# Attention terms of a graph kernel: left terms summed along rows on VectorE in place of transposes and products on TensorE

**Profiler page.** One profiled execution on the slowest core, in us unless ns is written; L12 is line 12 of the kernel. 1 busy time (PEld: TensorE's weight loads), 2 busy tenths in 40 slices (PEclk: granted clock), 3 DMA queues, 4 the chain that ended last, 5 costly groups with the idle time before them and its releaser, 6 DMA issues.

```text
span 1190.1 us, 21890 instructions
## 1 busy us (share of the span) xinstructions
PE 1098.1 (92%) x8459; PEld 848.8 (71%) x8459; DVE 673.2 (57%) x2020; ACT 402.7 (34%) x860; POOL 364.1 (31%) x550
## 2 busy tenths in 40 slices
PE   0589999999999999999999999999999999999980
PEld 0355665667888886667888888676677677989960
DVE  7967568893454657521455452355544656455566
ACT  2645665537555622121121221222222322211124
POOL 7830011001000006752111113575556112465210
PEclk9999999999999999999999999999999999999995
DMA  4210010007789645434445533343334220122003
GB/s 162 91 47 18 19 26 19 19 10 174 176 171 221 155 109 166 140 102 132 163 151 165 181 113 115 93 133 98 107 103 125 90 85 23 50 57 61 24 10 110
DMA packets 114248, 119.54 MB, mean 100 GB/s; under 512 B 55016, under 2 KB 92771, under 8 KB 114126
## 3 DMA queue, kind: packets, MB, share of 16 engines
q1 hardware_dynamic: 94844, 77.59, 23.5%
q0 software_dynamic: 12032, 27.45, 8.1%
q10 hardware_dynamic: 7262, 13.04, 3.2%
HBM read 65.31 MB, written 35.50 MB: 85 GB/s over the span
## 4 chain that ended last, share of the span: by engine, by line
PE 83%; DVE 9%; ACT 3%; POOL 3%; issue 1%; DMA 1%; SPq 0%; DVEq 0%; ACTq 0%; POOLq 0%
PE ps L628 22%; PE ps L587 16%; PE ps L2263 10%; PE ps L1015 8%; PE ps L986 4%; PE ps L2305 3%; PE ps L1119 3%; PE ps L1121 3%; PE ps L1043 2%; PE ps L1145 2%; PE ps L1125 2%; PE ps L1123 2%; PE ps L1028 1%; POOL st L919 1%; POOL CT L1885 1%
## 5 line engine op out<-in xcount | busy, mean ns | idle before, releaser
L628 PE MATMUL ps<-big,pairB 128*128 128x250 fp8e4 (+1 forms) x2600 | 285.7, 267 | 1.4 <-DMA pairB<-xin 1.2
L628 PEld LDWEIGHTS ps<-big,pairB 128*128 128x128 f16 x2600 | 246.3, 98 | 31.7 <-DMA pairB<-xin 1.5
L2263 PE MATMUL ps<-pairA,adj 125*125 125x512 f16 x625 | 190.7, 388 | 0.2 <-ACT adj L2194 0.2
L919 POOL TENSOR_TENSOR st<-st,mhalf 125x1 f32<-125x1 f32 x100 | 63.2, 632 | 327.6 <-DVE st L1594 326.1
L587 PE MATMUL ps<-adj,pairB 125*128 125x250 fp8e4 (+1 forms) x1300 | 146.3, 267 | 1.2 <-DVE pairB L1656 1.2
L587 PEld LDWEIGHTS ps<-adj,pairB 125*128 125x128 f16 x1300 | 123.3, 99 | 15.6 <-DVE pairB L1656 1.5
L2194 ACT ACTIVATE adj<-ps 125x450 fp8e4<-125x450 f32 (+6 forms) x191 | 97.4, 518 | 94.1 <-PE ps L2305 81.8
L2263 PEld LDWEIGHTS ps<-pairA,adj 125*125 125x125 fp8e4 x625 | 79.8, 140 | 38.7 <-issue 2.7
L1015 PE MATMUL ps<-pairA,adj 125*125 125x512 f16 x450 | 98.4, 379 | 0.0
L1015 PEld LDWEIGHTS ps<-pairA,adj 125*125 125x125 fp8e4 x450 | 61.5, 137 | 35.3
L587 PE MATMUL ps<-adj,pairA 125*128 125x250 fp8e4 (+1 forms) x800 | 83.7, 265 | 0.0
(11 more groups left out here) (346 smaller groups left out, 1818.1 us busy)
## 6 DMA issues: line engine op xcount, KB each, us to landing
t_adjTp<-big SPq DMA_DIRECT2D x25, 416.0 KB, 3.7
big<-t_adjTp ACTq DMA_DIRECT2D x25, 416.0 KB, 4.6
pairB<-xin SPq DMA_DIRECT2D x98, 64.0 KB, 2.0
t_pairs<-pairA SPq DMA_DIRECT2D x50, 112.0 KB
t_xh<-work SPq DMA_DIRECT2D x13, 256.0 KB
pairB<-in_x SPq DMA_DIRECT2D x5, 640.0 KB, 9.8
t_h0p<-pairB SPq DMA_DIRECT2D x5, 640.0 KB, 2.9
work<-t_xh SPq DMA_DIRECT2D x25, 128.0 KB, 3.0
```

Source lines behind the costliest of these rows:

```text
L628: last = pe.matmul(out, half_pair(k, m, b)[:, FEAT * part + 128 * c:FEAT * part + 128 * (c + 1)], slots[:, s:s + n, m, 0:P, b], start=star ...
L919: g.tensor_tensor(st[:, 9:10], st[:, 8:9], k.mhalf[:, 0:1], ALU.pow).then_inc(S[rstd], 1)
L2263: last = pe.matmul(k.ps[0:P, 6 + t % 2, :], k.adj[:, j, PITCH * i:PITCH * i + P], k.pairA[:, j, :], start=(j == 0), stop=(j == TILES - 1))
```

**Starting point.**

| what | value |
|---|---|
| median of 3 runs | 1194.7 us (1194.62 to 1198.71) |
| the profiled execution | 1191.72 us, its span 1190.1 us |
| TensorE busy | 1098.1 us (92%) |
| VectorE busy | 673.2 us (57%) |
| ScalarE busy | 402.7 us (34%) |
| GpSimd busy | 364.1 us (31%) |
| mean granted TensorE clock | 0.982 |
| last search begins | 1152.47 us into the span |

**Reference program.**

```python
h = jnp.maximum(_layernorm(x), 0.0)                 # before layer 2
x = x + relu(layer_norm(gcn_conv(h)))               # layer 2
h = jnp.maximum(_layernorm(x), 0.0)                 # before layer 3
xt = (h @ weight).reshape(-1, 4, 64)                # layer 3: 4 heads of 64
alpha_l = einsum('ehd,hd->eh', xt[row], attn_l)     # the left terms, 4 numbers an edge
alpha_r = einsum('ehd,hd->eh', xt[col], attn_r)     # the right terms
alpha = softmax(leaky_relu(alpha_l + alpha_r, 0.01), axis=1)
tmp = einsum('nh,nhd->nd', alpha[:n], xt[col[:n]])
x = x + tile(tmp, 4)
```

**Change tried.** The four left terms of tiles 1 to 24 are no longer made on TensorE. Instead:

- VectorE spreads each of the four columns of `Wz` over a diagonal (`wide_columns`, two instructions of 512 numbers), TensorE sums these down with a matrix of ones (`wide`, at pair 0, u = 30), and ScalarE copies the result, so that each head's vector stands in every partition (`head_rows_out`, six copies).
- For tile `i`, VectorE multiplies `h` with each head's vector and sums along the row (`dot`, four instructions with an accumulated output, whose products go to PSUM and are not read). The dots of tile i-1 stand inside `norm_c(i)`, between its two scalings; those of tile 24 stand behind the loop.
- `h` is only centred, not scaled. The second `moments` goes: the skip's instruction sums the row as it writes it, one instruction turns the sum into minus the mean, and ScalarE squares the centred row with an accumulated output (`centre_x`). The deviations are made for 15 and for 9 tiles at once (`variances` on VectorE, `deviations_of` on GpSimd), and `halves` multiplies `left` with them.
- `turn_h` and `dense_z` stay for tile 0 alone. The four searches in the loop stand at u = 12 and 36 in place of 4 and 28. Behind the loop there are 43 spare products in place of 25, and VectorE's `verdict` on the vote stands behind the last `halves`, in front of `pick(4)`. For tile 24 ScalarE squares first and makes `h` second.
- `POOL_HEADS` is 0, so that `weigh` on GpSimd and `sum_heads` on ScalarE issue nothing but waits.

```diff
-    FINDS = [(10, 4), (10, 28), (11, 4), (11, 28)]
+    FINDS = [(10, 12), (10, 36), (11, 12), (11, 36)]
+        def deviations_of(part):
+            a, b = max(PARTS[part][0], 1), PARTS[part][1]
+            pool.wait_ge(*after("varied", part + 1))
+            g.tensor_tensor(deviations[:, a:b], spread[:, a:b], k.mhalf[:, a:b], ALU.pow).then_inc(LATE["rooted"][0], 1)
...
-            deviation(i, k.st2[i % 2], C, "var2", "rstd2", "nmr2")
+            if i == 0:
+                deviation(i, k.st2[i % 2], C, "var2", "rstd2", "nmr2")
...
+        def wide():
+            pe.wait_ge(*after("columns", 1))
+            pe.wait_ge(G["read"], TILES)
+            for c in range(KC):
+                last = pe.matmul(k.ps[0:P, 6 * c, :], k.ones[:, :], columns_wide[:, c, :, :].rearrange("f h n -> f (h n)"), start=True, stop=True)
...
-                if u == 14 and p >= 2:
-                    turn_h(2 * p - 3)
-                if u == 20 and p >= 2:
-                    dense_z(2 * p - 3)
+                if p == 0 and u == 30:
+                    wide()
...
-                if u == 40 and p >= 1:
-                    turn_h(2 * p - 2)
-                if u == 46 and p >= 1:
-                    dense_z(2 * p - 2)
+                if u == 40 and p == 1:
+                    turn_h(0)
+                if u == 46 and p == 1:
+                    dense_z(0)
...
         keep_warm(12)
-        turn_h(TILES - 2)
-        dense_z(TILES - 2)
         ballots()
-        keep_warm(8)
-        turn_h(TILES - 1)
-        dense_z(TILES - 1)
-        keep_warm(5)
+        keep_warm(31)
...
+        def centre_x(i):
+            act.wait_ge(C["var2"], i + 1)
...
+            if i < TILES - 1:
+                s.activation(k.ho[i % 2][:, :], k.x3[:, i, :], ACT.Relu, bias=k.st2[i % 2][:, 7:8]).then_inc(C["h"], 1)
...
+            s.activation(squares, k.x3[:, i, :], ACT.Square, bias=k.st2[i % 2][:, 7:8],
+                         accum_out=spread[:, i:i + 1]).then_inc(LATE["squared"][0], 1)
+            if i == TILES - 1:
+                s.activation(k.ho[i % 2][:, :], k.x3[:, i, :], ACT.Relu, bias=k.st2[i % 2][:, 7:8]).then_inc(C["h"], 1)
...
+            own.link(v.tensor_tensor(left[:, :, first:b], left[:, :, first:b],
+                                     deviations[:, first:b].unsqueeze(1).to_broadcast([P, HEADS, b - first]), ALU.mult))
...
+        def dot(i, heads):
+
+            dve.wait_ge(C["h"], i + 1)
...
+            for h in heads:
+                last = stt(out=products[h], in0=k.ho[i % 2], scalar=1.0, in1=head_rows[h], op0=ALU.mult, op1=ALU.mult,
+                           accum_out=left[:, h, i:i + 1])
...
             own.link(stt(out=c, in0=c, scalar=st[:, 7:8], in1=k.gamma[:, :], op0=ALU.add, op1=ALU.mult))
+            if i >= 2:
+                dot(i - 1, range(HEADS - pool_heads(i - 1)))
             dve.wait_ge(C["rstd"], i + 1)
...
-            moments(i, C, k.st2[i % 2], k.x3[:, tile, :], "var2")
+            v.tensor_scalar(st2[:, 7:8], st2[:, 6:7], -1.0 / FEAT, None, ALU.mult).then_inc(C["var2"], 1)
...
+        variances(1)
+        dot(TILES - 1, range(HEADS))
+        halves(*PARTS[1])
         dve.wait_ge(T["found"], 5)
         verdict()
-        halves(*PARTS[1])
         pick(4, 7)
```

More of the change, by code:

```diff
@@ L711, in main @@
     most = big_f[:, 1840:1840 + TILES]
+    squares, summed = (k.W1[0:P, n, :] for n in range(KC))
+    products = [k.ps[0:P, 6 * (h % 2), FEAT * (h // 2):FEAT * (h // 2 + 1)] for h in range(HEADS)]
+    head_pair = k.W2[0:P, :, :].rearrange("p h f -> p (h f)").rearrange("p (h f) -> p h f", h=2)
+    head_rows = [k.b1, k.b2, head_pair[:, 0, :], head_pair[:, 1, :]]
+    weighted = [k.far_rows[0:P, :, :].rearrange("p k s -> p (k s)"), big_f[:, 2824:2824 + FEAT]]
+    columns_wide = k.big[:, 0:KC * HEADS * 512].bitcast(F32).rearrange("f (c h n) -> f c h n", c=KC, h=HEADS)
+    spread, deviations = k.rsB, k.rsD
+    LATE = {"columns": (A["x"], TILES), "wide": (A["product"], TILES), "rows": (A["hi"], TILES), "dotted": (B["x"], TILES),
+            "weighted": (B["rstd"], TILES), "squared": (A["copied"], NP), "varied": (A["lo"], TILES), "rooted": (B["nmr"], TILES)}
     one_hot = k.CT_all[:, :, :].rearrange("p t c -> p (t c)")[:, 0:1563].bitcast(BF16)[:, 0:NODES]
@@ L743, in h_of, with after, pool_heads, summed_until @@
         return xbuf[i // 2 % 2][1][0:P, FEAT * (i % 2):FEAT * (i % 2 + 1)]
+    def after(name, n):
+        sem, before = LATE[name]
+        return sem, before + n
+    def pool_heads(i):
+        return POOL_HEADS if 1 <= i < TILES - 1 else 0
+    def summed_until(i):
+        return 1 + sum(pool_heads(n) for n in range(i + 1))
     def turns(i, rounds):
@@ L1146, in dense_c @@
             last.then_inc(C["product"], 1)
+        def wide():
[3 more added lines that the diff above has]
+                last = pe.matmul(k.ps[0:P, 6 * c, :], k.ones[:, :], columns_wide[:, c, :, :].rearrange("f h n -> f (h n)"), start=True, stop=True)
+            last.then_inc(LATE["wide"][0], 1)
         def turn_h(i):
             pe.wait_ge(C["h"], i + 1)
-            if i >= 2:
-                pe.wait_ge(C["turned_out"], i - 1)
+            pe.wait_ge(*after("rows", 1))
             for c in range(KC):
@@ L1359, in split_s, with head_rows_out, sum_heads @@
             s.activation(k.pairB[:, GRU_ORDER[i], 0:FEAT], k.ho[i % 2][:, :], ACT.Copy).then_inc(G["hi"], 1)
+        def head_rows_out():
+            act.wait_ge(*after("wide", 1))
+            for c in range(KC):
+                part = slice(128 * c, 128 * (c + 1))
+                s.copy(k.b1[:, part], k.ps[0:P, 6 * c, 0:128])
+                s.copy(k.b2[:, part], k.ps[0:P, 6 * c, 128:256])
+                last = s.copy(head_pair[:, :, part], k.ps[0:P, 6 * c, 256:512].rearrange("p (h n) -> p h n", h=2))
+            last.then_inc(LATE["rows"][0], 1)
+        def centre_x(i):
+            act.wait_ge(C["var2"], i + 1)
+            if i >= 3:
+                act.wait_ge(*after("dotted", i - 2))
+                act.wait_ge(*after("weighted", sum(pool_heads(n) for n in range(i - 1))))
+            if i < TILES - 1:
+                s.activation(k.ho[i % 2][:, :], k.x3[:, i, :], ACT.Relu, bias=k.st2[i % 2][:, 7:8]).then_inc(C["h"], 1)
+            if i == 1:
+                act.wait_ge(C["product_z"], 1)
+            else:
+                act.wait_ge(*after("squared", i - 1))
+            s.activation(squares, k.x3[:, i, :], ACT.Square, bias=k.st2[i % 2][:, 7:8],
+                         accum_out=spread[:, i:i + 1]).then_inc(LATE["squared"][0], 1)
+            if i == TILES - 1:
+                s.activation(k.ho[i % 2][:, :], k.x3[:, i, :], ACT.Relu, bias=k.st2[i % 2][:, 7:8]).then_inc(C["h"], 1)
+        def sum_heads(i):
+            for n in range(pool_heads(i)):
+                act.wait_ge(*after("weighted", sum(pool_heads(m) for m in range(i)) + n + 1))
+                act.wait_ge(C["z"], summed_until(i - 1) + n)
+                s.activation(summed, weighted[(POOL_HEADS * i + n) % 2], ACT.Copy,
+                             accum_out=left[:, HEADS - 1 - n, i:i + 1]).then_inc(C["z"], 1)
         def norm_x(i):
             act.wait_ge(C["nmr2"], i + 1)
-            if i >= 2:
-                act.wait_ge(C["turned"], i - 1)
             s.activation(k.ho[i % 2][:, :], k.x3[:, i, :], ACT.Relu, bias=k.st2[i % 2][:, 10:11],
@@ L1434, in rest @@
         def rest(i):
[L1435 to L1437 removed]
+            if i == 0:
+                norm_x(i)
+                turned_h_out(i)
+                z_copy(i)
+                return
+            centre_x(i)
+            sum_heads(i - 1)
         for p in range(NP):
+            if p == 0:
+                head_rows_out()
             if p >= 2:
```

60 lines of the change are left out of this document (48 added, 12 removed).

**After the run.** New time over old: 0.9925, so faster.

The changed kernel takes 1185.6 us (1184.4 to 1188.2, five runs) against 1196.0 us of the kernel before in the same comparison. The ratio is 0.9925, with a 95% interval of 0.9912 to 0.9938: 9 us faster. Run once more beside other kernels it gave 1184.9 us and 0.9924 (0.9911 to 0.9936). The terms behind that total were less good: two were too cautious, and one of the rivals, the clock, happened beside the forecast, so that part of the agreement is luck.

What follows compares the result with a forecast made beforehand. TensorE, busy 92%, bounds the loop; from the last pair the chain changes engine at every step. 9.94 us earlier in the loop and 2.1 later behind it give 7.8 off the median: 1186.9 us, range 1184.3 to 1192.5 (8 in 10).

Steps and rivals of the forecast that it cites:

- the clock: Last searches: TensorE's clock falls before them, 4.53 us take up to 9.06, 1191.4 us in all; chance 0.12.
- The loop: TensorE, pairs 2 to 11: a transpose and a product fewer per tile, 11.0 us; 9.94 us earlier with waits and ones.
- The two waits of pair 2: TensorE in pair 2: two waits of 0.46 and 0.20 us go with the removed instructions.
- ScalarE's copies: Six copies of the head vectors at pair 0 end before the pair's sums are ready; nothing, bounded by 1.5 us.
- The price of a dot: VectorE, one accumulating multiplication of 256 numbers, d: 0.45 us taken, between 0.34 and 0.69.
- the part for the readout: VectorE, within each dot: a small instruction's readout, 0.144 us, of which some overlaps.
- the first rival: VectorE's dots run at half rate with readout not overlapped, bounding the whole loop: 1195.5 or 1202.3 us; chance 0.08.
- The rest of a tile: VectorE's time for a tile apart from its four dots: 3.2 us, so 5.0 us a tile with dots.
- The last three tiles: VectorE has three tiles in a row, until minus the mean of tile 24: 9.6 + 12d us.
- The tail: From minus the mean of tile 24 to the last searches: square, h, dots, multiplication, thirds; 1.38 + 4d + 1.23 us.
- threshold for VectorE: Dot price from which a never idle VectorE sets the searches' start: d = 0.67 us.
- The fourth: Rival: an uncounted handover holds TensorE 1 us in each pair, no gain, 1194 to 1196 us; chance 0.05.

Runs made afterwards that it cites:

- eight dots: Changed kernel with four more dots a tile whose sums nobody reads; 1197.2 us, ratio 1.0015 to the kernel before.
- the 13 executions of the table: All profiled executions: the kernel before, the changed kernel twice and its edited variants; clock falls 2.2 to 5.6 us after the end of the spare products.
- the two tail versions: Changed kernel with dot products to SBUF, dots of tile 23 later, 27 or 28 spare products; 1183.9 and 1182.3 us, ratios 0.9903 and 0.9912.

**Why the forecast was right, and where its terms were off.**

**The loop: mechanism right, term 0.8 us too small.** `dense_c(22)` came 1133.84 - 978.49 = 155.35 us into the stage before and 1126.31 - 981.74 = 144.57 after: 10.8 us earlier against 9.94. Ten pairs at 1.136 us gave 11.4 us and not 11.0 (a product begins 0.02 to 0.03 later than its duration in the chain lets one think). The two waits of pair 2 gave 1.1 us and not the 0.66 of their idle time: around a wait the steps are longer too, as the transpose ahead of the 0.46 us takes 0.38 us and not 0.21, and the product behind it 0.46 and not 0.36. The product with the ones cost its 1.72 us. ScalarE's copies hid, as forecast: they ended at 986.9, and the pair's sums were ready at 989.7. The row of the product with the ones, with its 1.72 us up to the next:

```profile
983.68 1.88 PE L1196 MATMUL ps<-big,ones 128*125 128x512 f32 x4
985.40 4.25 PE L588 MATMUL ps<-adj,pairB 125*128 125x250 fp8e4 x38
```

**The price of a dot: 0.38 and not 0.45 us.** It lay between my bounds of 0.34 and 0.69. What failed is the part for the readout: it costs no step of its own, since the next dot begins with it. Dots whose products went to SBUF had steps of 0.35; their products were also bf16, so the other 0.03 us belong to PSUM as the target or to the type, and no run separates the two. The forecast says that no accumulating form on VectorE is in the trace of before. That is wrong: line 1966, at the start of the program, has twelve, in a form with one input, and each shows the readout as 0.08 us that begin beside the end of the main instruction.

```profile
6.98 0.63 DVE L1966 TENSOR_SCALAR_CACHE_REDUCE adj<-adj 128x400 f16<-128x400 int32 x1
7.53 0.08 DVE L1966 DVE_READ_ACCUMULATOR adj<-adj 128x1 f32 x1
```

Its two widths, 400 and 125 numbers in 0.63 and 0.34 us, give 1.05 ns a number, the full rate, with an accumulator. With these rows the upper bound, built on ScalarE's readout of 0.19 us and no overlap, would have been lower, and so would the chance of the first rival. The forecast also held that a readout of its own makes d = 0.34 impossible; with products to SBUF the step came to 0.35, so a separate readout need not cost time. The rest of a tile took 4.51 - 1.49 = 3.02 us (4.51 is a tile's turn on VectorE, 1.49 its four dots, the first with a step of 0.35) and not 3.2, so a tile took 4.5 and not 5.0 us.

**The last three tiles.** VectorE had them in a row, as forecast, from 1127.56 to 1141.18: 13.6 us and not 15.0. The tail from there took 1145.69 - 1141.18 = 4.51 us, forecast 4.4, but by another way: the dots ended at 1143.9, and the power of nine numbers on GpSimd, which I had taken as hidden, ended at 1144.05; the multiplication began at 1144.53. The searches began 0.75 us later than before, measured from `dense_c(22)`, where the forecast had 2.1.

```profile
1142.23 1.82 POOL L1002 TENSOR_TENSOR rsD<-rsB,mhalf 125x9 f32<-125x9 f32 x1 [3.32 <-ACT work L1424]
```

**The clock, the second rival, happened beside the forecast.** I gave it 0.12 and priced it at up to 4.5 us. It took 2.8 and 2.4 us in two runs of the changed kernel, and with it one of the forecast's own signs of being wrong came true, searches of over 5 us. Its reason, the gap, is not shown: with no gap at all the searches took 5.3 and 5.6 us, with gaps of 0.9 and 0.3 us 4.5, and with the same 1.2 us 7.4, 6.9 and 5.6. Only the gap of 5.1 us, in two kernels, gave the lower clock from the first search on.

**The sum.** 10.78 - 0.75 = 10.03 us from the stage, 2.8 back, 0.8 behind the searches, taken as scatter: 8.1 us, where the forecast had 7.8 from 9.9 - 2.1. The loop and the dots were underrated by 2.2 us and the clock's 2.8 us left out, so the mechanism was right and the closeness of the total is luck. The comparison of whole runs gives 9.0 us (7.4 to 10.5 by the interval).

**The first rival, halved rate,** is refuted by the step of 0.38 us. Its threshold for VectorE, 0.67 us a dot, was a little low: with the measured rest of a tile, 1080.2 + 96d passes the changed kernel's 1142.4 + 16 (d - 0.38) at d = 0.70. With eight dots, as good as 0.73 us each, VectorE's own chain set the searches, though TensorE waited only once and not at each `dense_c`. **The fourth,** an uncounted handover in each pair, is refuted: TensorE has no wait between pair 2 and pair 12 in the changed kernel. That the moved searches cost TensorE nothing is right; that their place is free was not said, and it isn't: at the old steps they cost 0.9 us. The verdict's new place is worth 0.6 us, the order of square and `h` 0.4; each of these three is one profile, read against a stage that repeats to 0.01 us.

**What to carry to other kernels.**

Work moved from a full engine to a half idle one is hidden only up to the last turn: ask how many turns stand in a row behind the last overlap, and multiply the cost by that number; here 16 of the 96 dots, those of the last three tiles and of the tail, stood on the path. Before two profiles are compared, find the last point ahead of the change and measure from it, since whole runs scatter more than such an edit is worth. And when the end of a stage waits for thin matmuls, look at the granted clock in them, in more than one execution: at the lower level these took 8.2 us in place of 4.5, and the fall came at another point each time.

**What was not expected of the hardware.**

- The readout of VectorE's accumulator is an instruction of 0.08 us (output in SBUF) or 0.14 us (output in PSUM) beside which the next instruction runs; the step of an accumulating multiplication of 256 f32 numbers is 0.35 us with the products to SBUF as bf16 and 0.38 us with the products to PSUM as f32.
- GpSimd's power of one number a partition took 0.54 us in the kernel before from 1105 us on (up to 0.86 earlier). In the first profile of the changed kernel it took 0.75 to 0.78 us in tiles 3 to 5, 0.56 us in tiles 6 to 18, with VectorE's dots beside it as well, and 0.78 us from tile 19 on. The cause is open. Nine numbers took 1.82 us.
- ScalarE's `h` with a mean but no scale from a pointer took 0.50 us in place of 0.60.
- Where the clock falls behind dense work of TensorE varied from 2.2 to 5.6 us over the 13 executions of the table, and by 0.3 to 0.5 us between executions of one kernel. Open.
- Between the last dot and the next instruction that waits for it and for GpSimd, 0.60 us passed in the changed kernel (0.5 from GpSimd's end) and 0.44 and 0.46 in the two tail versions. With eight dots, where GpSimd had ended 1.3 us before, it was 0.09 us, and without dots the same instruction followed GpSimd's end by 0.13 us. Open.
